# Batch 1's residual rows kept in place for the feed-forward layer, and the first layer's normalization in pairs beside the output product

**Profile.** The page is one execution under the profiler, slowest core; times in us unless marked ns, Lnnn a source line. Parts: engine busy times, 40 slices in busy tenths (PEclk is TensorE's granted clock), DMA queues, the critical chain, the costliest instruction groups (busy, mean ns, idle before and its releaser), DMA issues. The chain is left out here.

```text
span 6118.1 us, 77390 instructions
## 1 busy us (share of the span) xinstructions
PE 4578.6 (75%) x28836; PEld 2581.7 (42%) x28836; DVE 4078.3 (67%) x9293; ACT 2495.0 (41%) x5579; POOL 983.7 (16%) x725
## 2 busy tenths in 40 slices
PE   5614766666585667766666799589997989997998
PEld 2302333333342333433333355355654555653354
DVE  5989888888825988888888221567765367764123
ACT  3614666666703666666667000123333023333000
POOL 1101101111001111011110000244332144431000
PEclk8656666666696666666666899789999989999999
DMA  1000000000021000000000400200002100003201
GB/s 48 8 1 8 10 4 9 10 9 4 32 82 42 8 10 9 9 5 9 9 4 32 138 38 0 103 20 28 20 28 93 62 20 28 20 25 116 92 0 55
DMA packets 99583, 190.60 MB, mean 31 GB/s; under 512 B 8691, under 2 KB 58483, under 8 KB 98165
## 3 DMA queue, kind: packets, MB, share of 16 engines
q1 hardware_dynamic: 99188, 185.49, 8.7%
HBM read 135.13 MB, written 50.33 MB: 30 GB/s over the span
## 5 line engine op out<-in xcount | busy, mean ns | idle before, releaser
L918 ACT ACTIVATE junk<-a_arena 128x1024 bf16<-128x1024 f32 (+6 forms) x1792 | 1458.3, 816 | 383.8 <-DVE a_arena L1070 350.1
L742 PE MATMUL bank<-KS,QS 96*128 96x512 f32 (+2 forms) x704 | 343.6, 571 | 541.8 <-DVE a_arena L1010 266.9
L784 PE MATMUL bank<-QS,KS 97*128 97x512 f32 x576 | 403.9, 701 | 294.3 <-ACT a_arena L926 294.3
L926 ACT ACTIVATE a_arena<-bank 128x512 f32<-128x512 f32 x576 | 327.7, 591 | 606.3 <-PE bank L789 518.1
L1801 DVE TENSOR_REDUCE b_arena<-bank 128x1 f32<-128x512 f32 (+3 forms) x768 | 400.6, 554 | 260.4 <-PE bank L1491 146.3
L1688 ACT ACTIVATE b_arena<-bank 128x512 f32<-128x512 f32 (+3 forms) x768 | 339.8, 491 | 481.3 <-PE bank L1519 268.1
L1264 POOL TENSOR_TENSOR a_arena<-a_arena,halves 128x4 f32<-128x4 f32 (+1 forms) x64 | 117.9, 1841 | 2499.1 <-DVE a_arena L1028 2499.1
L809 PE MATMUL bank<-a_arena 128*32 128x128 f32 x4608 | 335.5, 403 | 238.4 <-DVE a_arena L1152 236.1
L1883 POOL CAST QK_B<-b_arena 32x1024 fp32r<-32x1024 f32 x256 | 418.3, 1634 | 559.8 <-DVE b_arena L1784 525.1
L241 PE MATMUL bank<-f_all 128*128 128x512 f32 x1024 | 483.2, 594 | 0.0
L1010 DVE TENSOR_SCALAR_CACHE_REDUCE a_arena<-bank 128x1024 f32<-128x1024 f32 (+6 forms) x448 | 356.4, 823 | 112.0 <-PE bank L743 82.5
(11 more groups left out here) (231 smaller groups left out, 8609.1 us busy)
## 6 DMA issues: line engine op xcount, KB each, us to landing
b_arena<-in_b_w SPq DMA_DIRECT2D x48, 512.0 KB, 3.2
a_arena<-n_L_attn_a_hidden_states SPq DMA_DIRECT2D x32, 512.0 KB, 3.6
f_all<-x SPq DMA_DIRECT2D x32, 512.0 KB, 12.2
b_arena<-x SPq DMA_DIRECT2D x32, 512.0 KB, 4.2
f_all<-in_f_w SPq DMA_DIRECT2D x8, 1184.0 KB, 10.7
a_arena<-in_a_wq SPq DMA_DIRECT2D x16, 512.0 KB, 3.4
ot<-a_arena SPq DMA_DIRECT2D x128, 64.0 KB, 1.7
a_arena<-in_a_wo SPq DMA_DIRECT2D x16, 512.0 KB, 6.9
```

Source lines behind the costliest of these rows:

```text
L742: pe.matmul(dst[:, c:c + w], q, keys[:, c:c + w], start=True, stop=(c + w < n))
L784: pe.matmul(dst.rearrange("p (h n) -> p h n", h=HG), a_KS[0:97, par, kt * P:kt * P + P], a_QS[0:97, par, :, i * P:i * P + P], start=True, ...
L918: act.activation(a_junk[:, m % 2, 0:n], a_S[:, K % 2, where], ACT.Sign, bias=a_t[:, K % 2, k, x:x + 1], scale=-1.0, accum_out=a_acc[:, K % ...
```

**Old kernel.**

| what | us |
|---|---|
| median of three runs | 6128.2 |
| the profiled execution | 6119.94 |
| its span | 6118.1 |
| TensorE busy in the span | 4578.6 (75%) |
| VectorE busy | 4078.3 (67%) |
| ScalarE busy | 2495.0 (41%) |
| GpSimd busy | 983.7 (16%) |

**Reference program.**

```python
x = x + attn_a(layernorm(x))   # 32 heads of 32, 8 key heads, rope, top-128 mask per row, softmax, @ Wo.T
x = x + ffn(layernorm(x))      # x @ weight.T + top-2 of 8 low-rank experts, chosen by a gate
x = x + attn_b(layernorm(x))   # 32 heads, rope, causal softmax, @ Wo.T + bo
x = x + ffn(layernorm(x))      # the same weights again
```

**Modification.** In both attention layers batch 1's residual rows are fetched straight into the places where the feed-forward layer works on them. They go ahead of batch 0's rows and of the weights in SyncE's order. The output product is added to them there, and they are neither stored to HBM nor fetched again. The statistics of all sixteen tiles, the scales of the first eight and the first two norms are taken within the output product's loop. TensorE waits for the last two banks before it leaves an attention layer.

In the first attention layer the token tiles have eight slots in place of four. Batch 1's tiles are fetched during batch 0's output product, each after the slot's product has been added; batch 0's residual tile is fetched behind it. Six of batch 1's tiles have their statistics and four their norms taken there. The small scale steps run on pairs of tiles.

```diff
-            w, lb, xx, rows, work = places[0]
+            w, lb, xn, xT, rows, work = places[0]
             F["W"], F["B"] = part(w, KT, NCOL), part(lb, DM)
-            F["xn"], F["xT"] = part(xx, 2, DM), part(xx + 2 * DM, 2, KT, P)
...
-        F1 = ffn_layer(1, x1, x2, ((0, 9472, 10496, 14592, 30720),
-                                   [24064 + DM * k for k in range(6)] + [39936 + DM * k for k in range(5)]
-                                   + [15872 + DM * k for k in range(5)]))
-        F2 = ffn_layer(2, x3, out2, ((16384, 49184, 45088, 50208, 4096),
-                                     [25856 + DM * k for k in range(12)] + [DM * k for k in range(4)]))
...
-        def ffn_x_in(sp, F, t0, t1):
-            for t in range(t0, t1):
-                sp.dma_start(F["x"][t], F["src"][t * P:t * P + P, :]).then_inc(F["s"]["x"][t // 4], 16)
-
-        def ffn_prefetch(sp, F):
+        F1 = ffn_layer(1, x1, x2, ((39936, 25088, 26624, 28672, 26112, 30720),
+                                   [DM * k for k in range(15)] + [24064]))
+        F2 = ffn_layer(2, x3, out2, ((16384, 49184, 42016, 0, 50208, 4096),
+                                     [25856 + DM * k for k in range(12)] + [45088 + DM * k for k in range(4)]))
+
+        def rest_loaded(eng, F, t):
+
+            if t < 4:
+                eng.wait_ge(dma["xo"][t], (48, 96)[F["n"] - 1])
+            else:
+                eng.wait_ge(dma["fw"][t - 4], 16 * F["n"])
+
+        def ffn_prefetch(sp, F, rest):
 
             s = F["s"]
+            for t in range(NT):
+                sp.dma_start(F["x"][NT + t], rest[SEQ + t * P:SEQ + t * P + P, :]).then_inc(dma["xo"][t] if t < 4 else dma["fw"][t - 4], 16)
+            for t in range(NT):
+                sp.dma_start(F["x"][t], F["src"][t * P:t * P + P, :]).then_inc(s["x"][t // 4], 16)
             for c in range(4):
                 sp.dma_start(F["W"][:, 2 * c:2 * c + 2, :].rearrange("p k n -> p (k n)"),
                              I["f_w"][:, 2 * c * NCOL:2 * (c + 1) * NCOL]).then_inc(s["w"], 16)
-            ffn_x_in(sp, F, 0, NT)
             sp.dma_start(F["row"], I["f_rows"]).then_inc(s["misc"], 16)
             sp.dma_start(F["gw2T"][0:HID, :], I["f_gw2"]).then_inc(s["misc"], 16)
             sp.dma_start(F["B"], I["f_lora_B"]).then_inc(s["misc"], 16)
...
         def ffn_sync(sp, F):
             s = F["s"]
-            ffn_x_in(sp, F, NT, NTOK)
...
-            if t % 4 == 0:
+            if t < NT and t % 4 == 0:
                 dve.wait_ge(s["x"][t // 4], F["x0"] + 64)
...
+        def ffn_beside_output(dve, F, ch, t):
+
+            step, inv_sqrt, scales, norm = ffn_steps(dve, F, ch)
+            ffn_stats(dve, F, ch, NT + t)
+            if 2 <= t <= 5:
+                ffn_stats(dve, F, ch, 2 * t - 4)
+                ffn_stats(dve, F, ch, 2 * t - 3)
+            if t == 6:
+                scales(0)
+                norm(0)
+                norm(1)
+
+        def ffn_vector(dve, F, ch):
+            s = F["s"]
+            step, inv_sqrt, scales, norm = ffn_steps(dve, F, ch)
...
             dve.wait_ge(s["misc"], 48)
-            scales(0)
-            norm(0)
-            norm(1)
+            scales(1)
             for t in range(NTOK):
                 if t + 2 < NTOK:
                     norm(t + 2)
-                if 1 <= t <= 4:
-                    ffn_stats(dve, F, ch, NT + 2 * t - 2)
-                    ffn_stats(dve, F, ch, NT + 2 * t - 1)
                 dve.wait_ge(s["m_full"], t + 1)
                 dve.tensor_tensor(F["x"][t], F["x"][t], F_BANK[:, t % 2, :], ALU.add).then_inc(s["m_free"], 1)
-                if t == 5:
-                    scales(1)
...
-        a_XL = a_S.rearrange("p s n -> p (s n)")[:, 0:4 * DM].rearrange("p (t n) -> p t n", t=4)
+        a_XL = a_S.rearrange("p s n -> p (s n)")[:, 0:NT * DM].rearrange("p (t n) -> p t n", t=NT)
...
             def x_tile(b, t):
-                if t >= 4:
-                    sp.wait_ge(a["st_full"], AT_ST["x", b, t - 4, 1] + 1)
-                sp.dma_start(a_XL[:, t % 4, :], x_in[b * SEQ + t * P:b * SEQ + t * P + P, :]).then_inc(a["xl"][t % 4], 16)
+                sp.dma_start(a_XL[:, t, :], x_in[b * SEQ + t * P:b * SEQ + t * P + P, :]).then_inc(a["xl"][t], 16)
...
             for b in range(BATCH):
-                if b:
-                    sp.wait_ge(a["o_full"], 16 * b)
-                for t in range(4):
-                    x_tile(b, t)
-                weights(b * NG)
-                for t in range(4, NT):
-                    x_tile(b, t)
+                if b == 0:
+                    for t in range(4):
+                        x_tile(0, t)
+                    weights(0)
+                    for t in range(4, NT):
+                        x_tile(0, t)
...
                 if b + 1 == BATCH:
-                    ffn_prefetch(sp, F1)
+                    ffn_prefetch(sp, F1, x_in)
+                    break
+                weights((b + 1) * NG)
                 for t in range(NT + 4):
+                    if 1 <= t <= NT:
+                        sp.wait_ge(a["o_free"], 2 * t)
+                        x_tile(b + 1, t - 1)
                     if t >= 4:
...
+            pe.wait_ge(a["o_free"], 16 * BATCH)
...
             def stats(b, t):
-                dve.wait_ge(a["xl"][t % 4], 16 * (2 * b + t // 4 + 1))
-                x = a_XL[:, t % 4, :]
+                dve.wait_ge(a["xl"][t], 16 * (b + 1))
+                x = a_XL[:, t, :]
                 ch.mark(dve.bn_stats(a_st[:, 0, :], x[:, 0:512]))
                 step(dve.bn_stats(a_st[:, 1, :], x[:, 512:1024]))
                 step(dve.bn_aggr(a_mean[:, t, :], a_st))
-                dve.tensor_scalar(a_ve[:, t:t + 1], a_mean[:, t, 1:2], LN_EPS, None, ALU.add).then_inc(a["ln_var"], 1)
-
-            def norm(b, t):
-                r, tt, ve = a_r[:, t:t + 1], a_lt[:, t % 4:t % 4 + 1], a_ve[:, t:t + 1]
-                dve.wait_ge(a["pool"], POOL_AT["ln", b, t] + 1)
-                step(dve.reciprocal(r, a_lsd[:, t:t + 1]))
+                if t % 2:
+                    dve.tensor_scalar(a_ve[:, t - 1:t + 1], a_mean[:, t - 1:t + 1, 1], LN_EPS, None,
+                                      ALU.add).then_inc(a["ln_var"], 1)
+
+            def norms(b, g):
+                pair = slice(2 * g, 2 * g + 2)
+                r, tt, ve = a_r[:, pair], a_lt[:, 0:2], a_ve[:, pair]
+                dve.wait_ge(a["pool"], POOL_AT["ln", b, g] + 1)
+                step(dve.reciprocal(r, a_lsd[:, pair]))
                 step(dve.tensor_tensor(tt, ve, r, ALU.mult))
                 step(dve.tensor_tensor(tt, tt, r, ALU.mult))
                 step(dve.tensor_scalar(tt, tt, -0.5, 1.5, ALU.mult, ALU.add))
                 step(dve.tensor_tensor(r, r, tt, ALU.mult))
-                x = a_XL[:, t % 4, :]
-                dve.tensor_scalar(x, x, a_mean[:, t, 0:1], r, ALU.subtract, ALU.mult).then_inc(a["x_norm"], 1)
+                for t in (2 * g, 2 * g + 1):
+                    x = a_XL[:, t, :]
+                    dve.tensor_scalar(x, x, a_mean[:, t, 0:1], a_r[:, t:t + 1], ALU.subtract, ALU.mult).then_inc(a["x_norm"], 1)
...
-                stats(b, 0)
-                for t in range(NT):
-                    if t + 1 < NT:
-                        stats(b, t + 1)
-                    norm(b, t)
+                if b == 0:
+                    stats(0, 0)
+                    stats(0, 1)
+                    for g in range(NT // 2):
+                        if 2 * g + 2 < NT:
+                            stats(0, 2 * g + 2)
+                            stats(0, 2 * g + 3)
+                        norms(0, g)
+                else:
+                    stats(b, 6)
+                    norms(b, 2)
+                    stats(b, 7)
+                    norms(b, 3)
...
                 for t in range(NT):
-                    dve.wait_ge(a["xo"][t % 4], 16 * (2 * b + t // 4 + 1))
+                    if b + 1 < BATCH:
+                        dve.wait_ge(a["xo"][t % 4], 16 * (t // 4 + 1))
+                    else:
+                        rest_loaded(dve, F1, t)
                     for c in range(2):
                         n = 16 * b + 2 * t + c
                         dve.wait_ge(a["o_full"], n + 1)
-                        x = a_EX[:, t % 4, c * 512:c * 512 + 512]
+                        rows = a_EX[:, t % 4, :] if b + 1 < BATCH else F1["x"][NT + t]
+                        x = rows[:, c * 512:c * 512 + 512]
                         dve.tensor_tensor(x, x, bank[:, n % 2, :], ALU.add).then_inc(a["o_free"], 1)
                     if b + 1 == BATCH:
-                        ffn_stats(dve, F1, f_ch[0], t)
+                        dve.wait_ge(a["o_free"], 16 * b + 2 * t + 2)
+                        ffn_beside_output(dve, F1, f_ch[0], t)
+                    if b + 1 < BATCH:
+                        if t >= 2:
+                            stats(b + 1, t - 2)
+                        if t in (4, 6):
+                            norms(b + 1, t // 2 - 2)
...
```

(57 more changed lines are left out.)

**Effect.** Run time went down by 1.4%.

The kernel after takes 6043.38 us, the median of four runs (6032.45 to 6047.72), beside 6126.62 us before (6123.5 to 6138.61, four runs). The ratio is 0.9855, with a 95% interval of 0.9842 to 0.9867: 83 us or 1.4% faster.

A forecast was written before the change was run, and what follows sets the result against it. The prediction took TensorE's standstills at the layers' joints in one serial program as what counts. Savings of 41 + 4 + 10 + 20 + 3 = 78 us led from 6128.2 to 6050 us, range 6034 to 6070.

The forecast's parts named there:

- Both of these waits, or holes: TensorE's idle 20.71 and 20.59 us in batch 1's output product, both attention layers: both close, about 41 us saved.
- Slow clock behind the holes: Weight loads at half pace and slow products behind the two output-product gaps: another 4 us estimated to return.
- The joints to the feed-forward layers: TensorE's wait for last statistics, scales and first norm before each feed-forward layer: 5 us saved each, together 10.
- The joint between the batches: First layer, batch 0's output product to batch 1's projection: 36.8 us falls to 17, 20 us saved.
- Pairs of small steps at the kernel's start: Small scale steps at the kernel's start, halved by working on pairs: 3 us saved.
- The traffic saved: Batch 1's rows neither stored nor fetched again: hidden, worth nothing by itself.
- The way to a slower kernel: Batch 0's residual rows, fetched one tile ahead, delay TensorE: 90 us lost, about 6140 us; chance of slower 0.02.

**Why the prediction was right, and where its terms were off.**

The main cause of the measured 83 us, worth 41 to 50 us of them, is the order in which SyncE issues the transfers. Batch 1's residual rows stood behind about 9.6 MB of weights and rows that were needed later, and TensorE, with both banks full, waited 20.7 us for them in each attention layer's output product. With these rows put last again in the changed kernel, and batch 0's rows behind the weights again, the time went from 6039.9 to 6089.6 us (+49.7 us) while the traffic stayed the same; with the tiles that fit the free slots (four, and three in the second layer) put first in the kernel before, and everything else as it was, it went from 6124.0 to 6082.8 us (-41.1 us). With the old order VectorE could add tile 0 30.2 us after SyncE began to issue the prefetch: 16.5 us passed until the residual rows' turn came and 13.6 us from their issue to the addition. With the new order the rows come first and the addition follows 7.0 us after their issue. The DMA page of the Trainium skill, "DMA: Bandwidth & Descriptors", section "Queues, rings and completion order", says that each SDMA engine consumes the descriptors of a ring in ring order; the traces agree in their effect, with 13.6 us behind the prefetch and 7.0 us ahead of it.

The rest of the gain lies at the joints: 22 us between the two batches of the first layer, shown by a kernel that again fetched and normalized batch 1's tiles only after batch 0's output product (+21.4 us); 15 us at the two joints to the feed-forward layers, read from the traces; and 3 us at the kernel's start. No run undid the joints to the feed-forward layers alone, but the wait there was 0.78 us in every kernel traced with the new work beside the product, with either order of issue, and 6.2 to 6.3 us in the two without it.

- Both of these waits, or holes, were forecast to close, worth 41 us. They closed (20.71 and 20.59 us to none).
- Slow clock behind the holes was taken as 4 us. It measured 3.2 and 1.4 us: in the two layers TensorE's work after the hole moved 23.9 and 22.0 us ahead, more than the 20.71 and 20.59 us of the holes. Windows of the kernel before show why, and one of the kernel after for the same joint; first the hole, the stretch behind it and the rest of the product, then the stretch behind the joint to F1, before and after (stretch, its us, busy us and instructions of PE, PEld, DVE, ACT, POOL; then the granted clock, DMA share, GB/s):

```profile
3424.70:3445.30 20.60, 0.00 (x0) 0.00 (x0) 0.78 (x2) 0.00 (x0) 0.00 (x0) 0.57 1.02 410
3445.30:3451.40 6.10, 6.05 (x8) 2.54 (x9) 1.91 (x4) 0.00 (x0) 0.00 (x0) 0.51 0.68 253
3451.40:3544.70 93.30, 93.28 (x218) 41.03 (x216) 17.38 (x31) 0.00 (x0) 0.00 (x0) 1.00 0.15 55
...
3550.90:3557.70 6.80, 6.80 (x22) 4.65 (x23) 1.36 (x2) 2.34 (x4) 0.00 (x0) 0.54 1.01 387
```

```profile
3497.30:3504.00 6.70, 5.62 (x26) 3.58 (x27) 4.04 (x11) 2.15 (x4) 1.64 (x1) 1.00 0.00 0
```

  After 20.6 us without a product the clock was 0.51 of full speed for 6.1 us and 1.00 from then on. The Trainium skill, "TensorE: Matmul & The Clock Gate", part 1, names two levels, 1.2 GHz when idle and 2.4 GHz when busy; these rows agree (0.51 behind the hole, 1.00 in the dense product after it). In one execution of the changed kernel, though, the lower level also came in attention B's dense work, with 0.50 over 3.4 us in which TensorE was busy throughout, so there the measurement decides.
- The joints to the feed-forward layers were taken as 5 us each. They gave 8.0 and 7.1 us, so this term was sized too small. In the first layer the wait alone gave 6.19 - 0.78 = 5.4 us; the rest is clock. Before, the stretch behind this joint ran at 0.54, and it took 3.59 us from the first transposition to the first product and 3.20 us for the first four products; after, at 1.00, it took 2.32 and 1.88 us, 1.3 us less each. The forecast gave a clock term to the holes and none to the joints.
- The joint between the batches was taken as 17 us left and 20 saved. It took 14.5 us, 22.3 saved; with batch 1's fetches and normalization put back behind the product the kernel took 6061.3 us, 21.4 us more. Of the 22.3 us, 20 come from the work beside the product and 2.3 from pairs and slots.
- Pairs of small steps at the kernel's start were taken as 3 us: the first projection starts at 37.08 instead of 39.68 us, 2.6 us.
- The traffic saved was taken as worth nothing by itself. Nothing contradicts that: the kernel with 16.8 MB less but the old order still waited 20.93 us, and the one with the new order and all the traffic gained 41 us. What is left of its holes (5.75 and 1.87 us) comes from rows of batch 0 behind the weights, for which VectorE waited 16.36 us in the first layer. That a free queue is worth nothing at all was not measured.
- The way to a slower kernel was residual tiles of batch 0 that come late, fetched one ahead behind a store, at some 11 us for each of eight tiles. They do come late for VectorE, but not for TensorE. VectorE in the changed kernel, batch 0's output product:

```profile
1810.36 0.69 DVE L1253 TENSOR_TENSOR a_arena<-a_arena,bank 128x512 f32<-128x512 f32 x1 [5.06 <-DMA a_arena<-n_L_attn_a_hidden_states]
...
1824.11 0.69 DVE L1253 TENSOR_TENSOR a_arena<-a_arena,bank 128x512 f32<-128x512 f32 x1 [7.44 <-DMA a_arena<-n_L_attn_a_hidden_states]
```

  VectorE waits 5.06 and 7.44 us here until a tile lands, and it does so ahead of each of the last four tiles; TensorE's 256 matmuls still take 113.1 us (113.0 before). An estimate from these rows: 16 matmuls, one bank's group, take 6.9 us, so, counted back from the product's end at 1841.76, the addition at 1824.11 starts about 3 us after its group has ended at 1821.1, and TensorE wants the bank back only at 1828.0. The two banks cover the delay.

The parts measured in this profile are 2.6 us at the start, 22.3 between the batches, 23.9 + 8.0 at the first layer's product and joint, and 22.0 + 7.1 at the second's: 85.9 us where 78 were forecast. The clock took 11.4 us of it back in attention B of this one execution, which leaves 74.5 us beside the 72.2 us between the spans. The other 2.3 us lie between these places and were not traced one by one; slow clock falls differently there: the first 16 matmuls of the projection behind the joint between the batches took 7.10 us before, 9.49 us in this profile, and 7.11 us in a second execution of the same program. That second execution also lacked the four slow stretches in attention B, and its span was 6028.2 us. The forecast of 6050 us lies 6.6 us above the median of 6043.38 us: every place that it named gave time, and it sized both kinds of joint a little small, at the feed-forward joints because it gave them no clock term.

**What to carry to other kernels.**

When a bulk prefetch and a small load share one issuing queue, put the load that the next instruction needs ahead of the bulk, and look behind it for a second load with the same fault (here the rows for the statistics). Work for the next stage that fits beside a TensorE-bound product is worth the wait that it removes and, as at the first layer's joint here (5.4 us of wait, 2.6 us of clock), the slow clock behind that wait. A delay on VectorE that two banks cover cost TensorE nothing here, so read the gain from TensorE's gaps.

**What the runs showed of the hardware.**

- One program's executions differed by 17.7 us in span (6045.9 and 6028.2 us), and 11.1 us of it lay in 286.80 us of attention B that held four stretches of 3.4 to 10.3 us in which the granted clock was 0.50 while TensorE had been busy for 81.50 of the 85.40 us before the second of them. A single profile can thus misjudge a change by more than 10 us; aligning the same products in both traces shows where.
- Behind a gap the clock cost time on dense work twice: 6.1 us at 0.51 behind a gap of 20.6 us, and 6.8 us at 0.54 behind one of only 6.2 us. With the second gap cut to 0.78 us the stretch behind it ran at 1.00.
